# Threshold search and feature stage: VectorE counts 512 masks itself, fewer clock-keeping matmuls, and a new order of squares, scales and remainders

## The edit

In rounds 1 to 31 VectorE counts the last 512 elements of its own share with an accumulating comparison; PE folds that count in with a second small matmul, by a matrix of twos, ahead of ScalarE's. PE's own share is 512 smaller and the pieces are cut anew. The clock-keeping matmuls per round go from 5, 2, 2 to 3, 1, 1; the fillers after the search from 24 to 36 and from 8 to 14. The split of the first weights leaves VectorE's rounds: ScalarE rounds them after the search, GpSimd takes their remainders when the gains are there. Between the features the lists of ScalarE, VectorE and GpSimd are reordered, and ScalarE scales row tile 2. The small loads move to SyncE's queue; the caps are made one tile earlier. The core of the diff:

```diff
-    FIRST, SPLIT_FROM = 6, 2
+    FIRST, SELF = 6, 2 * WIDE
-    WARM_HIGH, WARM_LOW, WARM_FREE, EMB_FROM = 2, 2, 5, 6
+    WARM_HIGH, WARM_LOW, WARM_FREE, EMB_FROM = 1, 1, 3, 6
-    part_cuts = [0, 1792, 3328, 4352, T * N - SHARE]
-    high_cuts = [0, 512, 2048, 3840, T * N - SHARE_HIGH]
+    part_cuts = [0, 1792, 3328, T * N - SHARE - SELF]
+    high_cuts = [0, 1024, 2816, T * N - SHARE_HIGH - SELF]
...
 # SyncE: s_sb and flag load behind x tile 0, params and gains behind x tile 7 (before: ScalarE's queue)
...
 # GpSimd
+            e.wait_ge(c_gain, 2)
+            for k in range(KT):
+                split_w(0, k)
             for t in range(OWN):
                 row_scale(t)
-            for u in range(0, KT, 2):
-                feature_low(u)
-            for t in range(OWN, T):
-                row_scale(t)
+            feature_low(0)
+            feature_low(2)
+            row_scale(OWN)
+            row_scale(OWN + 1)
+            feature_low(4)
+            row_scale(OWN + 2)
+            feature_low(6)
+            row_scale(OWN + 3)
             split_w(1, 0)
+            feature_low(KT)
             split_w(1, 1)
-            feature_low(KT)
-            split_w(1, 2)
             feature_low(KT + 2)
             norm_scale(0, 0)
+            feature_low(KT + 4)
+            split_w(1, 2)
+            feature_low(KT + 6)
             split_w(1, 3)
-            feature_low(KT + 4)
-            split_w(1, 4)
-            feature_low(KT + 6)
             norm_scale(0, 1)
-            split_w(1, 5)
-            split_w(1, 6)
-            split_w(1, 7)
+            for k in range(4, KT):
+                split_w(1, k)
...
 # ScalarE, after the search
+            for k in range(KT):
+                split_w(0, k)
...
-            for t in range(OWN + 1):
+            for t in range(OWN):
                 row_squares(t)
+            e.wait_ge(f_rs, 2 * 2 + 2)
+            e.activation(keys[:, 2, :], x_at(2), ACT.Copy, scale=rsx[:, 2:3]).then_inc(f_diag, 1)
+            row_squares(OWN)
...
-            for t in range(OWN + 1, T):
-                row_squares(t)
+                if u in (3, 4, 6):
+                    row_squares({3: OWN + 1, 4: OWN + 2, 6: OWN + 3}[u])
...
 # VectorE, search
+                    if z:
+                        source, last = keys_high[:].bitcast(BF16) if on_high(z) else kv, cuts_of(z)[-1]
+                        e.tensor_scalar(mask[:, last:last + SELF], source[:, last:last + SELF], tested(z, on_high(z)), None,
+                                        ALU.is_lt, ALU.add, accum_out=self_cnt[:]).then_inc(y_self, 1)
...
-                    if SPLIT_FROM <= z < SPLIT_FROM + 2 * KT:
...
 # VectorE, features
-            scaled(2)
             scaled(3)
...
-            for u in range(3, KT):
-                feature_high(u)
+            feature_high(3)
+            scaled(OWN)
+            feature_high(5)
+            scaled(OWN + 1)
+            feature_high(7)
+            scaled(OWN + 2)
+            scaled(OWN + 3)
             for k in range(KT):
                 round_w(1, k)
-            for t in range(OWN, T):
-                scaled(t)
...
 # TensorE
                 if z and not alone:
+                    e.wait_ge(y_self, z)
+                    e.matmul(banks[:, SCORE + 1, 0:1], twop[:], self_cnt[:], start=True, stop=False)
                     e.wait_ge(y_act, z)
-                    e.matmul(banks[:, SCORE + 1, 0:1], allp[:], cnt[:], start=True, stop=True).then_inc(y_cnt, 1)
+                    e.matmul(banks[:, SCORE + 1, 0:1], allp[:], cnt[:], start=False, stop=True).then_inc(y_cnt, 1)
...
-                keep_warm(3 * WARM if alone else WARM_FREE if z < EMB_FROM else WARM_HIGH if on_high(z) else WARM_LOW)
+                keep_warm(36 if alone else WARM_FREE if z < EMB_FROM else WARM_HIGH if on_high(z) else WARM_LOW)
...
-            keep_warm(WARM)
-            e.wait_ge(c_pool, 9)
+            keep_warm(14)
+            e.wait_ge(c_pool, 10)
             part_row()
-            keep_warm_on_ties(WARM + 2, VALUE)
+            keep_warm_on_ties(WARM + 4, VALUE)
```

More of the change, by code:

```diff
@@ L114, in cond_block @@
     first_cnt = early("first_cnt", [P, T])
+    self_cnt, twop = early("self_cnt", [P, 1]), early("twop", [P, P])
     cnt, tot, reach, carry, need, limit = (early(n, [P, 1]) for n in ("cnt", "tot", "reach", "carry", "need", "limit"))
@@ L168, in heads_whole @@
         return heads_full0[:, k, :] if k < OWN else heads_full1[:, k - OWN, :]
-    whole_cuts = [0, 1024, 2560, 4096, 5632, 7168, T * N]
+    whole_cuts = [0, 1024, 2560, 4096, 5632, 7168, 7680, T * N]
     first_cuts = [FIRST * N, (FIRST + 1) * N, T * N]
-    part_cuts = [0, 1792, 3328, 4352, T * N - SHARE]
-    high_cuts = [0, 512, 2048, 3840, T * N - SHARE_HIGH]
+    part_cuts = [0, 1792, 3328, T * N - SHARE - SELF]
+    high_cuts = [0, 1024, 2816, T * N - SHARE_HIGH - SELF]
     def on_high(z):
@@ L208, in cond_block @@
         sem(n) for n in ("k_max", "k_exp", "k_key", "k_prod", "k_high", "k_done"))
-    y_first = sem("y_first")
+    y_first, y_self = sem("y_first"), sem("y_self")
     y_init, y_mask, y_act, y_sum, y_cnt, y_up = (sem(n) for n in ("y_init", "y_mask", "y_act", "y_sum", "y_cnt", "y_up"))
@@ L299, in _ @@
             e.dma_start(x_at(0), x_v[0]).then_inc(d_x[0], 16)
-            e.dma_start(x_at(1), x_v[1]).then_inc(d_x[1], 16)
+            e.dma_start(s_sb[:], s_in).then_inc(d_small, 16)
+            e.dma_start(flag[:], later[0, :].partition_broadcast(P)).then_inc(d_small, 16)
+            for t in range(1, 3):
+                e.dma_start(x_at(t), x_v[t]).then_inc(d_x[t], 16)
             e.dma_start(cond_row, cond[0, :].partition_broadcast(P)).then_inc(d_cond, 16)
-            for t in range(2, T):
+            for t in range(3, T):
                 e.dma_start(x_at(t), x_v[t]).then_inc(d_x[t], 16)
+            e.dma_start(params[0:KT, :], cond.rearrange("b (k p) -> (b k) p", p=P)).then_inc(d_par, 16)
+            e.dma_start(params[KT:3 * KT, :], b_emb.rearrange("(k p) -> k p", p=P)).then_inc(d_par, 16)
+            e.dma_start(params[3 * KT:4 * KT, :], g_norm.rearrange("(k p) -> k p", p=P)).then_inc(d_par, 16)
+            for h in range(2):
+                for n, g in enumerate((g_q, g_k)):
+                    e.dma_start(gains_t[h * DH:(h + 1) * DH, n:n + 1],
+                                g.rearrange("(d a) -> d a", a=1)).then_inc(d_gqk, 16)
             load_w(0)
@@ L372, in _ @@
             e.memset(allp[:], 1.0).then_inc(c_pool, 1)
+            e.memset(twop[:], 2.0).then_inc(c_pool, 1)
             e.memset(maxima[:].bitcast(F32), 0.0).then_inc(c_pool, 1)
@@ L530, in first_signs @@
                     e.activation(keys_high[:, piece], halves[:, piece, 1], ACT.Copy).then_inc(k_high, 1)
[L532 to L540, removed]
             for t in range(T):
@@ L936, in _ @@
                     keys_first(t)
-                if t == 1:
+                if t == 0:
                     e.wait_ge(c_pool, 4)
@@ L948, in _ @@
                     e.wait_ge(c_caps, 4)
+                if t == 1:
                     e.wait_ge(d_cond, 16)
@@ L1293, in _ @@
             e.wait_ge(d_par, 48)
-            e.wait_ge(c_pool, 8)
+            e.wait_ge(c_pool, 9)
             e.transpose(banks[:, NORM, 0:PARAMS], params, ident[0:PARAMS, 0:PARAMS]).then_inc(c_par, 1)
```

## What the kernel has to compute

```python
def _L0_cond_ref(emb_s, emb_t, attention_weights, k):
    adj = emb_s * emb_t * (softmax(attention_weights) / sqrt(n))
    adj = adj.at[:, diag, diag].set(-inf)
    _, idx = top_k(adj.reshape(g, n * n), k)          # k = 10240
    return zeros.at[rows, idx].set(1.0).reshape(g, n, n)

def _L1_cond_ref(x, emb, W_emb, b_emb, g_norm, W_qkv, g_q, g_k, W_out):
    scale, shift = split(emb @ W_emb + b_emb, 2)
    xn = _rms_norm(x, g_norm) * (1.0 + scale) + shift
    q, k, v = heads(xn @ W_qkv)
    o = softmax(_rms_norm(q, g_q) @ _rms_norm(k, g_k).T * d ** (-0.5)) @ v
    return o + o @ W_out

x = x + _L0_cond_ref(side, cond[:, None, :], x, 10240)
x = x + _L1_cond_ref(x, cond[:, None, :], W_emb, b_emb, g_norm, W_qkv, g_q, g_k, W_out)
```

## Where the time went without the edit

| what | value |
|---|---|
| time, median of 3 runs | 718.85 us (718.51 to 719.78) |
| profiled execution: its time, its span | 719.09 us, 717.4 us |
| PE busy | 651.7 us (91%) |
| DVE (VectorE) busy | 572.0 us (80%) |
| ACT (ScalarE) busy | 461.4 us (64%) |
| POOL (GpSimd) busy | 334.7 us (47%) |
| chain that ended last | PE 55%, DVE 26%, ACT 7%, issue 6%, POOL 4% |

### Profiler output for the unedited kernel

One profiled execution on the slowest core, in us unless ns is written; L12 is line 12 of the kernel. 1 busy time (PEld: TensorE's weight loads), 2 busy tenths in 40 slices (PEclk: granted clock), 3 DMA queues, 4 the chain that ended last, 5 costly groups with the idle time before them and its releaser, 6 DMA issues.

```text
span 717.4 us, 11166 instructions; the slowest of 8 cores (715.2 to 717.4 us)
## 1 busy us (share of the span) xinstructions
PE 651.7 (91%) x3970; PEld 531.9 (74%) x3990; DVE 572.0 (80%) x1087; ACT 461.4 (64%) x833; POOL 334.7 (47%) x261
## 2 busy tenths in 40 slices
PE   0899989999887899899999999999999999978997
PEld 0456667776337888788888888888888888866885
DVE  5988889999687567879879879879779778889934
ACT  2966666665775455776776776776866766766421
POOL 1000000000036724967758767758758664579640
PEclk9999999999898999999999999999999999999999
DMA  7991000000020020030030030030030000090003
GB/s 264 287 317 42 1 1 1 2 1 1 0 118 0 1 67 23 1 89 0 1 89 1 1 90 0 1 89 1 1 89 0 1 2 1 18 303 32 1 1 117
DMA packets 30614, 36.91 MB, mean 51 GB/s; under 512 B 1472, under 2 KB 26080, under 8 KB 29280
## 3 DMA queue, kind: packets, MB, share of 16 engines
q1 hardware_dynamic: 29888, 36.18, 17.0%
q10 hardware_dynamic: 672, 0.02, 0.1%
HBM read 32.00 MB, written 4.19 MB: 50 GB/s over the span
## 4 chain that ended last, share of the span: by engine, by line
PE 55%; DVE 26%; ACT 7%; issue 6%; POOL 4%; DMA 1%; SPq 0%; ACTq 0%; DVEq 0%; POOLq 0%
PE banks L1131 19%; PE banks L1313 10%; PE banks L1286 5%; DVE mask L679 5%; DVE prob_sum L879 4%; PE banks L1083 3%; PE banks L1199 3%; DVE half_max L865 3%; PE banks L1201 3%; PE banks L1171 2%; PE banks L1214 2%; PE banks L1219 2%; DVE raw L842 2%; PE banks L1155 2%; DVE tot L712 2%
## 5 line engine op out<-in xcount | busy, mean ns | idle before, releaser
L359 POOL TENSOR_TENSOR prob_low<-prob,prob_high 128x512 fp32r<-128x512 f32 x128 | 184.9, 1445 | 83.7 <-PE banks L1219 63.2
L1131 PE MATMUL banks<-w_high,xh 128*128 128x256 f32 (+1 forms) x512 | 162.1, 317 | 6.5 <-POOL w_low L335 2.6
L1131 PE MATMUL banks<-w_high,xl 128*128 128x256 f32 (+1 forms) x512 | 160.3, 313 | 0.0
L1131 PE MATMUL banks<-w_low,xh 128*128 128x256 f32 (+1 forms) x512 | 159.0, 310 | 0.0
L496 ACT ACTIVATE prob_high<-banks 128x512 fp32r<-128x512 f32 x128 | 76.5, 598 | 92.3 <-PE banks L1201 91.7
L879 DVE TENSOR_TENSOR prob_sum<-prob_sum,prob 128x512 f32<-128x512 f32 x112 | 119.6, 1068 | 9.1 <-ACT prob L501 8.2
L554 ACT ACTIVATE mask<-keys,tests 128x3328 bf16<-128x3328 f32 (+1 forms) x31 | 88.7, 2863 | 45.4 <-DVE tests L718 45.4
L1131 PEld LDWEIGHTS banks<-w_high,xh 128*128 128x128 f32 x512 | 97.6, 191 | 13.1 <-POOL w_low L335 5.3
L865 DVE TENSOR_REDUCE half_max<-banks 128x1 f32<-128x512 f32 x128 | 85.6, 684 | 17.7 <-PE banks L1171 17.2
L1131 PEld LDWEIGHTS banks<-w_high,xl 128*128 128x128 f32 x512 | 97.5, 190 | 2.3
L1131 PEld LDWEIGHTS banks<-w_low,xh 128*128 128x128 f32 x512 | 97.5, 190 | 1.7
(11 more groups left out here) (189 smaller groups left out, 1224.6 us busy)
## 6 DMA issues: line engine op xcount, KB each, us to landing
w_full<-in_L_cond_W_qkv SPq DMA_DIRECT2D x24, 512.0 KB, 8.7
wemb<-in_L_cond_W_emb SPq DMA_DIRECT2D x1, 8192.0 KB, 32.8
x_full<-in_L_cond_W_out SPq DMA_DIRECT2D x8, 512.0 KB, 10.2
x_own<-in_x SPq DMA_DIRECT2D x4, 512.0 KB, 8.7
x_rest<-in_x SPq DMA_DIRECT2D x4, 512.0 KB, 11.7
x_scr<-x_own SPq DMA_DIRECT2D x1, 2048.0 KB, 6.7
residual<-x_scr SPq DMA_DIRECT2D x1, 2048.0 KB, 19.0
out_x<-residual SPq DMA_DIRECT2D x8, 256.0 KB, 3.1
```

Source lines behind the costliest of these rows:

```text
L359: e.tensor_tensor(prob_low[:, w % 2, :], prob[:, w % 2, :], prob_high[:, w % 3, :].bitcast(F32), ALU.subtract).then_inc(t_lo, 1)
L1131: i = e.matmul(proj(t)[:, a0:3 * P], a[:, k, t * P:(t + 1) * P], b[gp % 2][:, k, a0:3 * P], start=(n == 0), stop=(n == TILE_MM - 1), skip_ ...
```

## Measured

The edit cost 3.0% of the run time.

The change made the kernel slower: 740.93 us (median, 740.59 to 742.13) against 719.32 us, ratio 1.0302 with a 95% interval of 1.0289 to 1.0314.

A forecast was written before the change was run, and what follows sets the result against it. The prediction took the search rounds' chain, the stretch after it and the features as on the path, then PE's chain. Early gain 2, late loss 1.5, ties 0.9, features 6 to 7: together 8 us, giving 710.8 us, range 706.5 to 715.0.

The forecast's parts named there:

- The step that failed: 15 late search rounds: the count comes last, so 0.1 us lost each, some 1.5 us.
- the other side that the prediction named: Search: fewer clock-keeping matmuls let the clock fall, about 1 us lost over half the rounds, end near 728 us; slower 0.07.
- Early rounds: 15 early search rounds: sums hide behind the reduction, so 0.15 us gained each, some 2 us.
- Ties: After the search: longer clock keeping holds the clock that stood at 0.50; row matmuls end about 0.9 us earlier.
- Features: PE's 4.29 us wait for scaled keys nearly goes, with some 2 us of slow matmuls; tiles start 6 to 7 us sooner.

## Afterwards

### Why the prediction was wrong

The main cause is the granted clock of TensorE in the 16 late search rounds. It had been 1.00 (2.4 GHz) in all of them; now it fell in the first, came back for single rounds and fell again, stood at 0.50 (1.2 GHz) from 160 to 180 us, and was 0.67 on the mean. The stretch from the count of round 15 to the last one grew from 80.36 to 108.32 us, by 27.96 us; the other stages together gave 5.9 us back, which leaves the 22.1 us that the span grew. With a single number changed in the kernel before, one clock-keeping matmul instead of two in these rounds, the kernel took 739.96 us against 719.24. With the late rounds as before and all the rest of the change, the clock was 1.00 from 120 to 180 us and two runs took 718.60 and 718.82 us.

Point by point:

- **The step that failed** is that late rounds were priced at full clock, a loss of 0.1 us each, some 1.5 us in all (it counted 15 of them; there are 16). Their own work was priced about right: at full clock, in the run with two fillers put back, such rounds took 4.43 and 4.64 us, against 4.59 us before. But the two things taken from PE, a filler that nobody reads and two counting matmuls, were treated as work that lies in waits or shortens the chain, and not as what holds the clock. The fillers lay off the path and set the speed of the path.
- **The fall of the clock in the search was the other side that the prediction named**, with 1 us a round over half the rounds and 728 us. The mechanism was that; its chance of 0.07 was far too small and its size too: the 16 rounds took 6.10 us on the mean ((196.69 - 99.16) / 16) instead of 4.59, a loss of 1.5 us a round, with single rounds from 4.6 to 7.7 us. The trace of before held a warning: the clock stood at 0.50 from 189 to 194 us, after fillers had run out and PE had waited 2.66 us, and nothing showed how much could be taken from the rounds before the same came there.
- **Both cuts matter.** With two fillers again but VectorE's count kept, the kernel was still 1.73% slower than before; with three, 0.68% slower. Only with two fillers and VectorE's count out of the late rounds did the clock hold, and then from the second of them on (on two of the eight cores from the third). On the mean of the eight cores the stretch from the count of round 15 to the last one took 80.3 us before, 95.2 us with one filler less and nothing else changed, 93.7 us with the change but two fillers, and 105.5 us with the change: one cut alone costs some 15 us, the other some 13, both 25. That the one filler nearly gives the time of the change (739.96 against 740.93 us) is in part chance: the change loses more in these rounds and gains some 6 us in the other stages.
- **A round at low clock costs more than its slower counting.** The 17 counting matmuls took 3.83 us. The 12 weight loads of the embedding, which fitted in the wait (1.42 us at full clock), took 2.68 us and stood ahead of the next round's count: its masks began at 166.92 and its count at 169.15 us, 2.23 us later, where it had been 1.21 us (115.11 to 116.32). Such a round takes 7.28 us, from 165.74 to 173.02.
- **Early rounds: right, and undersized.** 0.15 us a round was forecast and 3.48 / 15 = 0.23 us came; one filler (three in the first five rounds) was enough there, at clock 1.00 on all eight cores until the late rounds began. How much of it is each part, the count or the splits that left VectorE, was not separated.
- **Ties: right.** 0.9 us was forecast, 0.97 came, with the clock at 1.00 where it had been 0.50. That holds for five of the eight cores: three had kept 0.74 to 1.00 there and took 22.3 us, which became 22.7.
- **Features: the mechanism was right, and 6 to 7 us was too much.** 3.03 us came. The wait of 4.29 us for scaled keys went, but PE then waited 2.82 us for VectorE's work on the first token tiles, which stood behind eight weight roundings of 3.04 us, and lost clock once more (0.87 from 252 to 257 us). With the tiles put ahead of six roundings the stage was 3.7 us shorter on the slowest core (36.10 instead of 39.80 us). The wait that ends next on the same engine's list was not looked for.
- **The start was left out.** The condition row, now loaded behind row tile 2, made VectorE wait 2.76 us, and the first count came 2.25 us later. With two fillers in the late rounds it came at 40.87 us, and with the old order of loads besides at 37.57 us; on the mean of the eight cores at 39.4 and 37.3 us.

The Trainium skill, "TensorE: Matmul & The Clock Gate", Part 1, "What's actually happening", says that the gate sets PE's rate by how busy the engine has been, and knows two states, 1.2 and 2.4 GHz. The traces agree: a counting step takes 0.21 us where the granted clock is 0.50 and 0.10 us where it is 1.00, and taking out matmuls whose result nobody reads is enough to change one into the other.

Two things stay open. Even with the late rounds as before, the clock fell in the first of them on seven of eight cores (5.6 to 6.1 us instead of 4.6), which no core of the kernel before shows. The wait ahead of that round still held one filler where the kernel before has two, since its fillers go with the round before, and the early rounds ahead of it were those of the change; which of the two it is was not separated. And why VectorE's count lets the clock fall even where fillers make up its columns was not settled.

### What to carry to other kernels

Matmuls that keep the clock are on the path although no wait in the chain ends on them: before taking any out, or any real work from an engine that lives on them, treat the stretch as if it ran at half clock and ask what that costs; here some 28 us came of it, against 3.5 us gained by the same idea in the rounds before. Change the fillers of one stage at a time, and look at the granted clock of that stage first. When a wait is taken away, follow the lists of all engines to the next thing that the freed engine needs; here eight roundings ahead of a tile took half the gain.

### What the runs showed of the hardware that was not expected

One 512-column matmul a round, of some 36 PE instructions in a round of 4.6 us, decided between a granted clock of 1.00 and one of 0.55 to 0.78 in the windows after its fall: 20.7 us in 719. With one filler in the early rounds, whose first mask is there after 0.49 us instead of 1.15, the clock stayed at 1.00 in them on all eight cores; that the shorter wait is the reason was not tested.

The clock came back by itself and fell again, so runs and cores of one kernel differ: with the late rounds as before, the cores of one execution ended between 710.7 and 716.9 us, and with three fillers between 714.9 and 724.7 us, where those of the kernel before lay within 2.2 us in its trace (715.2 to 717.4) and within 5.0 us in all the runs used here. The stretch of the late rounds alone shows it best: 80.33 to 80.36 us on the eight cores before, 89.7 to 101.4 us with one filler less.

An accumulating comparison of 512 elements took VectorE 0.74 us on 16-bit keys as on 32-bit ones, in the early and in the late rounds alike, although plain pieces of 512 took 0.35 us on 16-bit keys and 0.48 us on 32-bit ones in the kernel before.
